# Two score heads of one row half in the causal layer's short group, without the semaphore between their matmuls

## The edit

The two heads of the causal layer's short group are now heads 0 and 2 (both in the lower half of the rows) in steps 0 and 1 of a quad, and heads 1 and 3 (both in the upper half) in steps 2 and 3. Before, they were heads 0 and 1, then 2 and 3. The wait on `s_tile` between the two matmuls of the group is gone. In the slots of the causal layer the order was shifted tile 0, score, shifted tile 1, score. Now it is shifted tiles 0 and 1, then both scores, where the scores lie in the lower half (widths of the shifted tiles there: 256 and 128), and shifted tile 0, both scores, shifted tile 1, where they lie in the upper half (shifted tiles 512 and 384 wide). VectorE writes the maxima to the columns of the heads concerned.

```diff
--- before.py
+++ after.py
@@ -234,6 +234,13 @@
 def order_of(kind, idx):
 
     return sum(u.kind in kind for u in UNITS[:idx])
+
+
+def score_group(j, i):
+
+    layer, part = j // (STEPS // 2), j % QT // 2
+    heads = slice(part, QH, 2) if layer and i == 0 else slice(2 * part, 2 * part + 2)
+    return heads, Q_ORDER[layer][j % 2][i]
 
 
 def of_step(i):
@@ -868,7 +875,7 @@
             def _(dve):
                 def pair_max(j, i):
                     layer, _, _, _, _ = of_step(j)
-                    v, first, qt = j // QT, j % QT // 2 * 2, Q_ORDER[layer][j % 2][i]
+                    v, (heads, qt) = j // QT, score_group(j, i)
                     n = (qt + 1) * P if layer else T
                     if j % QT == 0 and i == 0:
                         wait(dve, parts_ready, v - 1)
@@ -878,7 +885,7 @@
                         masked_by = const[:, MASK:MASK + P].unsqueeze(1).to_broadcast([P, 2, P])
                         dve.tensor_tensor(diagonal, diagonal, masked_by, ALU.add).then_inc(mask_added, 1)
                         dve.wait_ge(mask_added, 2 * (j - STEPS // 2) + i + 1)
-                    dve.reduce_max(row_max[:, v % 2, qt, first:first + 2], scores(layer, i)[:, :, 0:n], AX_X)\
+                    dve.reduce_max(row_max[:, v % 2, qt, heads], scores(layer, i)[:, :, 0:n], AX_X)\
                        .then_inc(s_max, 1)
 
                 def max_split(v):
@@ -1170,9 +1177,10 @@
                 ident = const[:, IDENT:IDENT + P]
                 side = [max(u.idx for u in UNITS if u.slot < 0 and u.bank == n) for n in AHEAD_BANKS]
 
-                def score_pair(j, i, heads):
+                def score_pair(j, i):
                     layer, _, _, _, _ = of_step(j)
-                    v, pair, qt = j // QT, j % QT // 2, Q_ORDER[layer][j % 2][i]
+                    v, (heads, qt) = j // QT, score_group(j, i)
+                    heads = range(QH)[heads]
                     n = (qt + 1) * P if layer else T
                     if j % QT == 0 and i == 0:
                         pe.wait_ge(rows_in[v % 3], rows_until(v))
@@ -1180,11 +1188,9 @@
                     wait(pe, s_max, 2 * j + i - 1 + (j == STEPS // 2 and i == 0))
                     if i == 0 and (j - LEAD) % QT == 3 and j >= 5:
                         pe.wait_ge(max_copied, (j - LEAD + 1) // QT + 1)
-                    for odd in heads:
-                        at = HALF * odd
-                        if layer and i == 0 and odd == 0:
-                            pe.wait_ge(s_tile, 4 * j + 1)
-                        mm = pe.matmul(scores(layer, i)[:, odd, 0:n], q_rows[at:at + QK_ROWS, v % 3, pair, qt * P:(qt + 1) * P],
+                    for place in (1, 0):
+                        pair, at = heads[place] // 2, HALF * (heads[place] % 2)
+                        mm = pe.matmul(scores(layer, i)[:, place, 0:n], q_rows[at:at + QK_ROWS, v % 3, pair, qt * P:(qt + 1) * P],
                                        k_rows[at:at + QK_ROWS, v % 3, pair, 0:n], start=True, stop=True)
                         mm.then_inc(s_tile, 1)
 
@@ -1312,25 +1318,22 @@
 
                 def slot(s):
                     j = s + LEAD
-                    if CAUSAL <= s and j < STEPS:
-
+
+                    beside = 1 if CAUSAL <= s and j % QT < 2 else 0
+                    if 0 <= s < STEPS:
                         shifted_tile(s, 0)
-                        score_pair(j, 0, (1,))
+                        if beside:
+                            shifted_tile(s, 1)
+                    if 0 <= j < STEPS:
+                        score_pair(j, 0)
+                    if 0 <= s < STEPS and not beside:
                         shifted_tile(s, 1)
-                        score_pair(j, 0, (0,))
-                    else:
-                        if 0 <= s < STEPS:
-                            shifted_tile(s, 0)
-                        if 0 <= j < STEPS:
-                            score_pair(j, 0, (1, 0))
-                        if 0 <= s < STEPS:
-                            shifted_tile(s, 1)
                     if 0 < s <= STEPS:
                         weigh(s - 1)
                     if 0 <= s < STEPS:
                         shifted_tile(s, 2)
                     if 0 <= j < STEPS:
-                        score_pair(j, 1, (1, 0))
+                        score_pair(j, 1)
                     if 0 <= s < STEPS:
                         shifted_tile(s, 3)
                     if s % QT == 2 and 0 <= s + 2 < STEPS:
```

## The program it belongs to

```python
x = x + _L0_attn_ref(_layernorm(x), ...)        # 32 heads of 16, no mask
x = x + _L0_ffn_ref(_layernorm(x), ...)
x = x + _L1_attn_ref(_layernorm(x), wq, wk, wv, wo)
x = x + _L1_ffn_ref(_layernorm(x), ...)

# _L1_attn_ref, n_heads = 32, hd = 16, T = 512
xq = rotary_pos_emb((x @ wq.T).reshape(B, T, n_heads, hd))
xk = rotary_pos_emb((x @ wk.T).reshape(B, T, n_heads, hd))
xv = (x @ wv.T).reshape(B, T, n_heads, hd)
scores = jnp.einsum('bqhd,bkhd->bhqk', xq, xk) * hd ** (-0.5)
scores = jnp.where(causal[None, None], scores, NEG_INF)
probs = jax.nn.softmax(scores, axis=-1)
out = jnp.einsum('bhqk,bkhd->bqhd', probs, xv).reshape(B, T, C)
return out @ wo.T
```

## Where the time went without the edit

| | before |
|---|---|
| median of 3 runs | 1303.7 us (1302.68 to 1311.62) |
| profiled execution, its own time | 1296.89 us |
| its span | 1295.2 us |
| TensorE matmul busy | 1226.5 us (95%) |
| TensorE weight loads | 682.0 us (53%) |
| VectorE busy | 950.4 us (73%) |
| ScalarE busy | 674.5 us (52%) |
| GpSimd busy | 414.6 us (32%) |
| chain of waits that ended last | PE 74%, DVE 11%, DMA 6%, issue 4% |
| granted TensorE clock, mean | 0.988 |

### One profiled run, no edit

One profiled execution on the slowest core, in us unless ns is written; L12 is line 12 of the kernel. 1 busy time (PEld: TensorE's weight loads), 2 busy tenths in 40 slices (PEclk: granted clock), 3 DMA queues, 4 the chain that ended last, 5 costly groups with the idle time before them and its releaser, 6 DMA issues.

```text
span 1295.2 us, 20365 instructions
## 1 busy us (share of the span) xinstructions
PE 1226.5 (95%) x6902; PEld 682.0 (53%) x6929; DVE 950.4 (73%) x1476; ACT 674.5 (52%) x1401; POOL 414.6 (32%) x586
## 2 busy tenths in 40 slices
PE   6999999999999999999999999999989999989978
PEld 5555455554545454454555545555545555555546
DVE  5676867668977678777888878987778687677433
ACT  3165655656655655545654444444445645535513
POOL 1242623014411343113312344453344433432410
PEclk9999999999999999999999999999999999989989
DMA  7746546567425643348323574444572452442220
GB/s 212 236 142 200 154 156 185 161 218 181 101 68 149 173 124 101 71 129 239 95 73 89 135 207 124 101 101 130 154 199 75 107 158 69 109 123 68 77 83 33
DMA packets 136594, 171.94 MB, mean 133 GB/s; under 512 B 31124, under 2 KB 61460, under 8 KB 136492
## 3 DMA queue, kind: packets, MB, share of 16 engines
q1 hardware_dynamic: 136492, 170.64, 47.7%
HBM read 92.94 MB, written 76.55 MB: 131 GB/s over the span
## 4 chain that ended last, share of the span: by engine, by line
PE 74%; DVE 11%; DMA 6%; issue 4%; SPq 2%; ACT 2%; POOL 1%; DVEq 0%; ACTq 0%
PE st L1200 13%; PE o L1217 12%; PE d L77 8%; PE s L1187 7%; PE d L78 7%; PE d L79 7%; DVE row_max L881 4%; DMA sums<-sums_dram 4%; PE s L77 2%; PE s L1227 2%; PE s L79 2%; PE s L78 2%; PE d L1259 1%; DVE s L879 1%; PE s L1301 1%
## 5 line engine op out<-in xcount | busy, mean ns | idle before, releaser
L1078 ACT ACTIVATE probs<-st 128x512 f32<-128x512 f32 (+3 forms) x1024 | 478.4, 518 | 416.1 <-PE st L1200 413.9
L881 DVE TENSOR_REDUCE row_max<-s 128x2 f32<-128x1024 f32 (+3 forms) x512 | 517.9, 1020 | 52.1 <-PE s L1187 42.6
L1187 PE MATMUL s<-k_rows,q_rows 48*128 48x512 f32 (+3 forms) x1024 | 345.3, 416 | 17.6 <-DVE row_max L881 8.1
L1200 PE MATMUL st<-q_rows,k_rows 50*128 50x512 f32 (+3 forms) x1024 | 350.5, 413 | 5.3 <-DMA q_rows<-max_rows 4.1
L1200 PEld LDWEIGHTS st<-q_rows,k_rows 50*128 50x128 f32 x1024 | 159.5, 185 | 277.3 <-ACT probs L1078 182.6
L1217 PE MATMUL o<-probs,v_all 128*17 128x512 f32 (+3 forms) x2048 | 228.8, 519 | 0.2 <-POOL probs L821 0.2
L1187 PEld LDWEIGHTS s<-k_rows,q_rows 48*128 48x128 f32 x1024 | 155.6, 185 | 51.1 <-issue 38.1
L879 DVE TENSOR_TENSOR s<-s,const 128x256 f32<-128x256 f32 x256 | 109.1, 426 | 78.1 <-PE s L1187 76.5
L820 POOL TENSOR_TENSOR gate<-zeros 128x1 f32<-128x1 f32 x128 | 25.2, 197 | 256.8 <-ACT probs L1078 256.6
L77 PE MATMUL d<-w_hi,xT_hi 128*128 128x512 f32 x216 | 92.9, 430 | 8.7 <-DVE xT_lo L996 7.9
L77 PE MATMUL d<-xT_hi,w_hi 128*128 128x512 f32 x200 | 84.6, 423 | 4.3 <-DVE xT_lo L925 2.5
(11 more groups left out here) (171 smaller groups left out, 1715.7 us busy)
## 6 DMA issues: line engine op xcount, KB each, us to landing
q_rows<-qk_parts SPq DMA_DIRECT2D x128, 192.0 KB, 3.8
k_rows<-qk_parts SPq DMA_DIRECT2D x128, 192.0 KB, 4.6
qk_parts<-stage_hi SPq DMA_DIRECT2D x32, 512.0 KB, 2.8
qk_parts<-stage_lo SPq DMA_DIRECT2D x64, 256.0 KB, 3.5
att_dram<-o_rows SPq DMA_DIRECT2D x64, 256.0 KB, 2.9
qk_parts<-stage_hi SPq DMA_DIRECT2D x64, 256.0 KB, 3.5
xa<-in_L_attn_x SPq DMA_DIRECT2D x32, 256.0 KB, 4.6
tmp<-att_dram SPq DMA_DIRECT2D x31, 256.0 KB
```

What stands on the lines that cost most here:

```text
L881: dve.reduce_max(row_max[:, v % 2, qt, first:first + 2], scores(layer, i)[:, :, 0:n], AX_X)\
L1078: act.activation(probs[:, i % 2, h, q0:T], st_bank[h % 2][:, q0:T], ACT.Exp, scale=SCALE)\
L1187: mm = pe.matmul(scores(layer, i)[:, odd, 0:n], q_rows[at:at + QK_ROWS, v % 3, pair, qt * P:(qt + 1) * P], k_rows[at:at + QK_ROWS, v % 3, ...
L1200: pe.matmul(st_bank[h % 2][:, q0:T], k_rows[at:at + MAX_ROWS, v % 3, h // 2, k * P:(k + 1) * P], q_rows[at:at + MAX_ROWS, v % 3, h // 2, q ...
```

## Measured

The edit saved 1.5% of the run time.

| | before | after |
|---|---|---|
| median of 4 runs | 1305.3 us (1302.68 to 1311.62) | 1287.15 us (1282.16 to 1288.86) |
| ratio | | 0.9848, 95% interval 0.9802 to 0.9894 |
| profiled execution, its own time | 1296.89 us | 1288.86 us |
| its span | 1295.2 us | 1287.1 us |
| granted TensorE clock, mean | 0.988 | 0.977 |

The change takes 18.2 us off the median, 1.5%; by the interval of the ratio it can be anything from 14 to 26 us. The two profiled executions lie only 8 us apart: this one of after spent 58.9 us at half clock (1.2 in place of 2.4 GHz), that of before 31.8 us (sums of the granted clock's stretches), and it lost 5.4 us in the first attention layer, where both kernels run the same code. The size of the gain is read from the medians. The traces, of one execution each, show where it arises.

The account below looks back on a forecast made before the run. The prediction took TensorE to bound the causal layer. At most 96 x 0.36 = 35 us saved, less an estimated third taken back, left 23 us net: 1303.7 - 23 = 1281 us, 8 in 10 between 1267 and 1294.

Parts of the forecast that it names:

- TensorE sets the pace in the causal layer: Causal layer: TensorE busy 507.80 us of the 535 us stretch, VectorE 426.99 us; the chain of waits runs through TensorE's matmuls.
- The wait costs a visible gap: Between the two short score matmuls: TensorE loads weights only after 0.30 us idle; such gaps sum to 32.6 us over 118 times.
- The size, 0.36 us a slot: Head of each causal slot, first shifted tile to weighing pass: shrinks from 0.91 to 0.55 us, at most 35 us over 96 slots.
- A quarter of the slots gives nothing: Causal slots with shifted tiles 512 wide: the next shifted tile waits for the first exponential, which does not move; counted zero.
- A third is taken back by VectorE and the mask on GpSimd: Causal layer: VectorE, at 427 of some 500 us, and GpSimd's mask take back an estimated third of 35 us, leaving 23 net.
- The way to the slower side: Half the slots, scores ahead of second shifted tile: its exponential 0.15 us later, 10 us lost, 1313 us; chance of slower 0.04.

## Afterwards

### Why the prediction was right, and where its sizes were off

**The main cause.** The gain comes from the removed semaphore wait between the two short score matmuls. With the wait put back and all else as changed, the kernel took 1311.79 us, against 1305.03 us before (ratio 1.0058). With the wait gone but the old order of the matmuls kept, it took 1283.48 us (0.9833). The change itself took 1287.15 us (0.9848, against 1305.3 us in its own series). The pairing of two heads of one half of the rows is what lets the wait go: both matmuls of the pair now lie on the same rows, and the kernel relies on their order in the program. The Trainium skill, page "PSUM — Partial Sum Buffer", section "PSUM bank collisions raise a hardware error", says that tiles of different rows cannot access one PSUM bank at the same time and that software has to keep them apart, which is what the wait did; no run here let them collide.

**TensorE sets the pace in the causal layer: right.** In the timeline of after, 0.29 us less at the head of a slot is 0.29 us less for the slot in most slots with tiles 384, 256 or 128 wide.

**The wait costs a visible gap: right.** It was 0.30 us of idle ahead of the second weight load, 32.6 us over 118 times from 660 to 1190 us. After, score weight loads wait 22.0 us over the whole span, 17.7 of them for VectorE.

**The size, 0.36 us a slot: too large.** The prediction took it from one slot, as 0.91 us for the piece from the first shifted tile to the weighing pass, less the 0.55 us that the second half of the same slot takes without a wait. The medians of the piece before are 0.90 us with tiles 384 wide, but 0.79 and 0.82 us with tiles 256 and 128 wide. After it is 0.62, 0.49 and 0.54 us: with tiles 384 wide, those of that slot, 0.62 came about where 0.55 had been taken. So the saving is 0.28 to 0.30 us, and the gross sum over the 96 slots of these three widths 28 us, not 35.

**A quarter of the slots gives nothing: right.** Where the shifted tiles are 512 wide, the piece shrinks by 0.26 us and the slot by 0.00. One such slot, before and then after:

```profile
1040.49 0.50 PE L1200 MATMUL st<-q_rows,k_rows 50*128 50x512 f32 x1
...
1041.40 0.41 PE L1217 MATMUL o<-probs,v_all 128*17 128x128 f32 x8
1041.74 0.49 PE L1200 MATMUL st<-q_rows,k_rows 50*128 50x512 f32 x1
```

```profile
1036.72 0.49 PE L1206 MATMUL st<-q_rows,k_rows 50*128 50x512 f32 x1
...
1037.38 0.41 PE L1223 MATMUL o<-probs,v_all 128*17 128x128 f32 x8
1037.90 0.49 PE L1206 MATMUL st<-q_rows,k_rows 50*128 50x512 f32 x1
```

The weighing pass comes 0.25 us sooner (0.66 in place of 0.91 us), but the next shifted tile only 0.07 us (1.18 in place of 1.25), since it needs the bank that ScalarE reads for the first exponential, and that exponential hangs on the first shifted tile. The rest goes at the fourth shifted tile. In the waits, TensorE's waiting for ScalarE grew from 60.1 to 81.6 us: the gap was turned into this wait.

**A third is taken back by VectorE and the mask on GpSimd: the share about right, and by luck; one of the two owners wrong.** 28 us gross became 18 us. The third was worked out from no row, and what took the time is only in part what was named: VectorE holds part of it, the mask next to nothing, and transfers, not named, hold a part. In a slot with tiles 256 wide, TensorE transposes the row maxima right behind the fourth shifted tile, in the bank of the short group, which VectorE must have reduced. Before, and then after:

```profile
1052.45 0.42 DVE L881 TENSOR_REDUCE row_max<-s 128x2 f32<-128x256 f32 x1
...
1052.99 0.34 PEld L1227 LDWEIGHTS s<-const,max_parts 128*8 128x8 f32 x4 [0.41 <-issue]
```

```profile
1048.34 0.42 DVE L888 TENSOR_REDUCE row_max<-s 128x2 f32<-128x256 f32 x1
...
1048.88 0.34 PEld L1233 LDWEIGHTS s<-const,max_parts 128*8 128x8 f32 x4 [0.69 <-issue]
1048.91 0.60 PE L1233 MATMUL s<-const,max_parts 128*8 128x128 f32 x4 [0.40 <-DVE row_max L888]
```

The maximum ends at 1052.87 and 1048.76 us, and the transposes' weights load 0.12 us later in both. TensorE comes 0.3 us sooner and waits for it. With 0.86 us of VectorE's work left out of each causal slot (and its wait for the row sums too, in both kernels compared), the slots with tiles 256 wide and no half clock near them gained 8.9 us (32 slots) instead of 4.7 (31), so VectorE's part is about 4 us, by the traces of one execution of each kernel. GpSimd's mask took nothing worth naming: in the page of after the weighing matmuls stand idle 0.8 us in all, 0.6 of it ended by the mask.

**What the prediction did not name: transfers at the stage boundaries, and the clock behind them.** Two windows of the trace of after at such a boundary (busy time of TensorE, its weight loads, VectorE, ScalarE, GpSimd, then granted clock, share of the DMA engines, GB/s):

```profile
953.00:959.00 6.00, 2.93 (x18) 1.18 (x16) 1.30 (x3) 2.18 (x5) 2.79 (x4) 0.85 1.01 215
959.00:965.00 6.00, 5.45 (x20) 3.85 (x24) 5.15 (x11) 0.68 (x2) 2.61 (x5) 0.58 0.51 156
```

The DMA engines are full, TensorE stands half of the first window, and its granted clock means 0.58 in the second: it has dropped from 2.4 to 1.2 GHz for much of it. The Trainium skill, page "TensorE: Matmul & The Clock Gate", section "HAM oscillation — how this bites in real kernels", tells the same course, a wait for data that drops the clock for the work behind it; the trace agrees (0.85, then 0.58). I took one such wait, VectorE's for the row sums, to be where the gain was lost. The runs did not bear this out: with that wait gone from both kernels, and the division by the sums with it, they took 1295.04 and 1275.07 us, 20.0 us apart, where 25 to 30 was expected. VectorE's wait had grown with the change, from 18.0 to 24.2 us over six times; but taking it out gained 12.1 us after the change and 10.0 us before it, 2 us more, and with 4 to 7 runs of each kernel that is within the scatter. Another transfer, of the maxima into the query rows, waited for 5.7 us in the one and 9.6 us in the other, took over. With VectorE's mask addition left out too they were 23.2 us apart (1286.54 and 1263.32 us). So of the 10 us missing, about 4 are VectorE's by the traces; the times alone do not part 23.2 from 20.0. How the other 6 divide between transfers, the clock and the scatter of the medians stays open. The scatter may hold much of it: the four runs of after lie within 7 us, the interval of the change allows 14 to 26 us, and with the old order and no wait the kernel ended 21.6 us below the one before.

**The way to the slower side did not come about.** It was that scores ahead of the second shifted tile delay its exponential and so cost 10 us. With the scores ahead of it that tile did start 0.11 to 0.12 us later (0.22 to 0.23 us behind the first shifted tile, in place of 0.11). But the slots have the same length with the old order and no wait as with the new one, in all four widths, to 0.01 us in the median.

**In sum.** Predicted 1281 us, measured 1287.15 us. Mechanism and silent quarter held. The saving in a slot was taken 0.07 us too large, 7 us over 96 slots; the amount given back was 10 us where 12 had been set, a guess that came near for reasons that were only in part its own.

### What to carry to other kernels

A wait of TensorE for its own earlier matmul can cost more than it looks: here 0.3 us of idle each time, and it lay on the path in 96 slots of 128. Before putting a semaphore between two matmuls that share a bank, see if other operands can be paired so that they follow each other on the same rows. Take a saving from each kind of slot, not from one, and follow it to the next thing that is anchored elsewhere (an exponential, a row maximum, a transfer), since there it turns into a new wait.

### What the runs showed that I had not expected

The order of the four matmuls at the head of a slot made no measurable difference once the wait was gone (1283.48 and 1287.15 us, ratios 0.9833 and 0.9848 with overlapping intervals), though it moves the second shifted tile. And VectorE's wait for the row sums' transfer, which comes six times in some 500 us, costs each kernel 10 to 12 us (1305.03 to 1295.04 us, and 1287.15 to 1275.07 us), more than half of what this change brought.
